# Attention with scores computed once, kept in a ring in SBUF, and a running maximum over keys

## What was changed

A chunk is now 256 queries, and a unit is two key tiles of 128 by two heads by 256 queries: 36 units per pair. TensorE computes the exact scores of a unit once, into one of two halves of four PSUM banks; ScalarE copies them to a ring of 14 units in SBUF; VectorE takes the running elementwise maximum over key tiles from PSUM. After a chunk's last unit the maximum is transposed on TensorE, reduced over keys, and spread back into PSUM. Eleven steps after its scores, a unit is shifted in the ring by VectorE, exponentiated in place by ScalarE, summed by GpSimd, and a step later weighed by TensorE. A PSUM half is free again when its maximum is taken, a ring place when its unit is weighed and summed. The rotation of the queries goes to GpSimd, and the low part is split there in two passes. The program is unrolled instead of looped over pairs. The input is loaded a second time for the residual instead of being kept, and the row sums are kept as two parts that are added at the end of a pair.

```diff
+CQ = 256
+NQ = S // CQ
+V0 = [c * (c + 1) // 2 for c in range(NQ + 1)]
+UN = V0[NQ]
+ADDS = 1 + sum(range(1, NQ))
+LEAD, RING = 11, 14
+FIRST_BLOCKS = [-8, -2, 4, 11]
+NEXT_BLOCKS = [-18, -11, -4, 7]
 G = 2
 NG = PAIRS // G
-LEAD = 23
...
-mp = sb(work, "mp", [P, 2, 2 * CB, NC])
-mrow = sb(work, "mrow", [P, 2 * CB])
-mhl = sb(work, "mhl", [P, 2, 2 * CB], BF16)
-MB = sb(work, "MB", [P, 3, 2, C])
-PT = sb(work, "PT", [P, 4, 2, C])
-acc = sb(work, "acc", [P, 2, 2, C])
+ring = sb(work, "ring", [P, RING, 2, 2, CQ])
+top = sb(work, "top", [P, 2, 2, CQ])
+acc = sb(work, "acc", [P, 2, 2, 2, CQ])
+mrow = sb(work, "mrow", [P, NQ, 4], F32R)
+identr = sb(work, "identr", [P, P], F32R)
...
+PROJECT_AT = {(FIRST_BLOCKS[k] if p == 0 else UN * p + NEXT_BLOCKS[k]): NC * p + k for p in range(PAIRS) for k in range(NC)}
+TURN_AT = {end_unit(n) + 1: n for n in range(CHUNKS)}
+SPREAD_AT = {max(end_unit(n) + 2, (first_unit(n - 1) + LEAD) if n else 0): n for n in range(CHUNKS)}
+SUM_AT = {end_unit(n) + LEAD + 1: n for n in range(CHUNKS)}
+STEPS = range(min(PROJECT_AT), TOTAL + LEAD + 2)
...
+        def scores(g):
+            p, c, i, n = unit(g)
+            if i == 0 and c % 2 == 0:
+                e.wait_ge(q_low, 2 * (NC * p + c // 2) + 2)
+            wait_half(e, "scores", g)
+            bank = half("scores", g)
+            qs = slice(CQ * (c % 2), CQ * (c % 2) + CQ)
+            for t in range(2):
+                out = ps[:, bank + t, :].rearrange("p (h q) -> p h q", h=2)
+                if i == c:
+                    t_.matmul(out[:, :, P * t:P * t + P], identb[:, :], maskb[:, :, :], start=True, stop=False, skip_group_check=True)
+                for hd in range(2):
+                    for k, (w, q) in enumerate(((0, QH), (0, QL), (1, QH))):
+                        last = t_.matmul(out[:, hd, :], K[hd][w][:, keys(i, t)], q[:, c // 2, hd, qs],
+                                         start=(k == 0 and i < c), stop=(k == 2), skip_group_check=(i == c))
+            last.then_inc(scored, 1)
+        def turn_maxima(n):
+            c = n % NQ
+            g = end_unit(n) - 1
+            wait_half(e, "turn", n)
+            e.wait_ge(max_done, g + 1)
+            bank = half("turn", n)
+            for hd in range(2):
+                for b in range(2):
+                    src = ring[:, g % RING, 0, hd, 0:P] if c == 0 and b == 0 else top[:, n % 2, hd, P * b:P * b + P]
+                    last = t_.transpose(ps[:, bank, P * (2 * hd + b):P * (2 * hd + b) + P], src, ident[:, :])
+            last.then_inc(turned, 1)
+        def spread_maxima(n):
+            e.wait_ge(row_max, n + 1)
+            if n >= 2:
+                e.wait_ge(shifted, end_unit(n - 2))
+            for k in range(4):
+                last = t_.matmul(ps[:, MB_BANK[n % 2], P * k:P * k + P], mrow[:, n % NQ, k:k + 1].to_broadcast([P, P]), identr[:, :],
+                                 start=True, stop=True)
             last.then_inc(max_spread, 1)
...
-        def max_pieces(p, w, last_pair):
-            for k in range(2):
-                d, c, i, hd, b, pc, key, width = piece(w, k)
-                if d and last_pair:
-                    return
-                if i == 0:
-                    e.wait_ge(q_high, job(p + d, c) + 1)
-                wait(e, piece_reduced, PIECES * p + 2 * w + k - 1)
-                diag = pc == c
-                last = t_.matmul(ps[:, N0 + k, 0:max(width, 2 * P)], QH[:, c, hd, P * b:P * b + P],
-                                 K[hd][0][:, key:key + max(width, 2 * P)], start=True, stop=not diag)
-                if diag:
-                    last = t_.matmul(ps[:, N0 + k, width - P:width], identb[:, :], maskb[:, 0, :], start=False, stop=True)
-                last.then_inc(piece_ready, 1)
...
+        def weigh_values(g):
+            p, c, i, n = unit(g)
+            e.wait_ge(probs_ready, g + 1)
+            if i == 0 and n >= 2:
+                e.wait_ge(out_copied, n - 1)
+            for t in range(2):
+                q0 = P if t and i == c else 0
+                for hd in range(2):
+                    last = t_.matmul(ps[64 * hd:64 * hd + 64, O_BANK[n % 2], q0:CQ], V[:, 2 * i + t, :], ring[:, g % RING, t, hd, q0:CQ],
+                                     start=(i == 0 and t == 0), stop=(i == c and t == 1))
+            last.then_inc(weighed, 1)
...
+        def maxima(g):
+            p, c, i, n = unit(g)
+            bank = half("scores", g)
+            a, b = (ps[:, bank + t, :].rearrange("p (h q) -> p h q", h=2) for t in range(2))
+            tile, best = ring[:, g % RING, 0, :, :], top[:, n % 2, :, :]
+            e.wait_ge(evicted, g + 1)
+            if i == 0:
+                if n >= 2:
+                    e.wait_ge(turned, n - 1)
+                q0 = 0 if c else P
+                v.tensor_tensor(best[:, :, q0:CQ], b[:, :, q0:CQ], tile[:, :, q0:CQ], ALU.max).then_inc(max_done, 1)
+                return
+            e.wait_ge(max_done, g)
+            v.tensor_tensor(best, a, best, ALU.max).then_inc(half_max, 1)
+            e.wait_ge(half_max, g - n)
+            q0 = P if i == c else 0
+            v.tensor_tensor(best[:, :, q0:CQ], b[:, :, q0:CQ], best[:, :, q0:CQ], ALU.max).then_inc(max_done, 1)
+        def row_maxima(n):
+            e.wait_ge(turned, n + 1)
+            if n >= NQ:
+                e.wait_ge(max_spread, n - NQ + 1)
+            v.reduce_max(mrow[:, n % NQ, :], ps[:, half("turn", n), :].rearrange("p (k x) -> p k x", k=4), AX.X).then_inc(row_max, 1)
...
+        def shift(g):
+            p, c, i, n = unit(g)
+            if i == 0:
+                e.wait_ge(max_spread, n + 1)
+            shifts = ps[:, MB_BANK[n % 2], :]
+            tile = ring[:, g % RING, :, :, :]
+            if i < c:
+                both = tile.rearrange("p t h q -> p t (h q)")
+                v.tensor_tensor(both, both, shifts.unsqueeze(1).to_broadcast([P, 2, 2 * CQ]), ALU.subtract).then_inc(shifted, 1)
             else:
+                a, b = tile[:, 0, :, :], tile[:, 1, :, P:CQ]
+                per_head = shifts.rearrange("p (h q) -> p h q", h=2)
+                v.tensor_tensor(a, a, per_head, ALU.subtract)
+                v.tensor_tensor(b, b, per_head[:, :, P:CQ], ALU.subtract).then_inc(shifted, 1)
...
-        def reduce_pieces(p, w, last_pair):
-            for k in range(2):
-                d, c, i, hd, b, pc, key, width = piece(w, k)
-                if d and last_pair:
-                    return
-                e.wait_ge(piece_ready, PIECES * p + 2 * w + k + 1)
-                v.reduce_max(mp[:, c % 2, hd * CB + b, pc:pc + 1], ps[:, N0 + k, 0:width], AX.X).then_inc(piece_reduced, 1)
...
+        for s in STEPS:
+            if is_unit(s - 1):
+                maxima(s - 1)
+            if s in TURN_AT:
+                row_maxima(TURN_AT[s])
+            if s in PROJECT_AT:
+                copy_abs_odd(PROJECT_AT[s])
+            if is_unit(s - LEAD):
+                shift(s - LEAD)
...
+        def high_part(b):
+            p, k = divmod(b, NC)
+            e.wait_ge(abs_copied, b + 1)
+            e.wait_ge(abs_copied_odd, b + 1)
+            e.wait_ge(q_full, 2 * (b + 1))
+            if p:
+                e.wait_ge(scored, UN * (p - 1) + V0[2 * k + 2])
+            e.activation(QH[:, k, :, :], Qf[:, :, :], ACT.Copy).then_inc(q_high, 1)
+        def evict(g):
+            e.wait_ge(scored, g + 1)
+            if g >= RING:
+                e.wait_ge(weighed, g - RING + 1)
+                e.wait_ge(probs_summed, adds_through(g - RING))
+            bank = half("scores", g)
+            e.activation(ring[:, g % RING, :, :, :].rearrange("p t h q -> p t (h q)"), ps[:, bank:bank + 2, :], ACT.Copy).then_inc(evicted, 1)
+        def exponentials(g):
+            p, c, i, n = unit(g)
+            tile = ring[:, g % RING, :, :, :]
+            e.wait_ge(shifted, g + 1)
+            if i < c:
+                e.activation(tile, tile, ACT.Exp, scale=SCALE).then_inc(probs_ready, 1)
+            else:
+                e.activation(tile[:, 0, :, :], tile[:, 0, :, :], ACT.Exp, scale=SCALE)
+                e.activation(tile[:, 1, :, P:CQ], tile[:, 1, :, P:CQ], ACT.Exp, scale=SCALE).then_inc(probs_ready, 1)
...
+        for s in STEPS:
+            if s in PROJECT_AT:
+                copy_rope(PROJECT_AT[s])
+                copy_abs(PROJECT_AT[s])
+            if is_unit(s):
+                evict(s)
+            if s - 4 in PROJECT_AT:
+                high_part(PROJECT_AT[s - 4])
+            if is_unit(s - LEAD):
+                exponentials(s - LEAD)
+            if s in SUM_AT:
+                copy_output(SUM_AT[s])
...
+        def cosines(b):
+            k = b % NC
+            e.wait_ge(tables_landed[k], 16)
+            e.wait_ge(rope_copied, b + 1)
+            if b:
+                e.wait_ge(q_full, 2 * b)
+            e.tensor_tensor(RC[:, :], RF[:, :], ropeT[:, 0, C * k:C * k + C], ALU.mult).then_inc(rope_mul, 1)
+        def sines(b):
+            k = b % NC
```

(250 more changed lines are left out.)

345 lines of the change are left out of this document (77 added, 268 removed).

## What the kernel has to compute

```python
q = jnp.concatenate([q_nope, q_pe], axis=-1)
k = jnp.concatenate([k_nope, k_rope], axis=-1)
scores = jnp.einsum('bqhd,bkhd->bhqk', q, k) * scale
causal = jnp.tril(jnp.ones((seq_len, seq_len), bool))
scores = jnp.where(causal[None, None], scores, -jnp.inf)
probs = jax.nn.softmax(scores.astype(jnp.float32), axis=-1).astype(q.dtype)
out = jnp.einsum('bqhk,bkhv->bqhv', probs, v).reshape(bs, seq_len, H * VDIM)
return out @ wo.T
```

## The kernel as it stood

| what | value |
|---|---|
| median of 3 runs | 1436.52 us (1432.25 to 1438.62) |
| span of the profiled execution | 1434.8 us |
| PE busy | 1297.5 us (90%) |
| DVE busy | 1042.8 us (73%) |
| POOL busy | 802.3 us (56%) |
| ACT busy | 559.4 us (39%) |

### Its profile

One profiled execution on the slowest core, in us unless ns is written; L12 is line 12 of the kernel. 1 busy time (PEld: TensorE's weight loads), 2 busy tenths in 40 slices (PEclk: granted clock), 3 DMA queues, 4 the chain that ended last, 5 costly groups with the idle time before them and its releaser, 6 DMA issues. The chain is left out here.

```text
span 1434.8 us, 19758 instructions
## 1 busy us (share of the span) xinstructions
PE 1297.5 (90%) x6512; PEld 795.0 (55%) x6512; DVE 1042.8 (73%) x1513; ACT 559.4 (39%) x728; POOL 802.3 (56%) x409
## 2 busy tenths in 40 slices
PE   6657999999999899999999999999999999678898
PEld 5644555455555455555555554545454554477787
DVE  4757888777877787778777887787787874555642
ACT  2443334343443444344343443434343434343432
POOL 2502557566766676577656756676567667623300
PEclk8887999999999999999999999999999999898999
DMA  9430000000000000000000000000000030385000
GB/s 264 158 107 23 15 15 16 8 32 16 15 8 30 15 15 22 15 15 15 23 23 15 7 23 23 15 7 30 15 22 7 16 96 8 107 244 120 0 16 30
DMA packets 39851, 59.18 MB, mean 41 GB/s; under 512 B 10128, under 2 KB 17936, under 8 KB 39552
## 3 DMA queue, kind: packets, MB, share of 16 engines
q1 hardware_dynamic: 38288, 56.57, 13.0%
q10 hardware_dynamic: 1120, 1.84, 0.4%
q0 software_dynamic: 400, 0.21, 0.1%
HBM read 35.01 MB, written 15.20 MB: 35 GB/s over the span
## 5 line engine op out<-in xcount | busy, mean ns | idle before, releaser
L1104 POOL TENSOR_TENSOR acc<-acc,PT 128x1024 f32<-128x1024 f32 (+3 forms) x288 | 587.3, 2039 | 294.4 <-ACT PT L1048 284.5
L971 DVE TENSOR_TENSOR PT<-ps,MB 128x1024 f32<-128x1024 f32 (+1 forms) x320 | 339.2, 1060 | 229.2 <-PE ps L857 150.7
L1048 ACT ACTIVATE PT<-PT 128x1024 f32<-128x1024 f32 (+1 forms) x320 | 297.6, 931 | 429.1 <-DVE PT L971 428.4
L947 DVE TENSOR_REDUCE mp<-ps 128x1 f32<-128x512 f32 (+3 forms) x640 | 358.5, 600 | 17.1 <-PE ps L838 12.6
L870 PE MATMUL ps<-PT,KN 128*64 128x512 f32 (+3 forms) x1280 | 305.1, 555 | 3.0 <-ACT Osb L1040 2.0
L857 PE MATMUL ps<-QH,k_hi 128*128 128x512 f32 (+2 forms) x640 | 281.9, 440 | 0.0
L838 PE MATMUL ps<-k_hi,QH 128*128 128x512 f32 (+2 forms) x640 | 220.6, 415 | 61.1 <-DVE mp L947 48.9
L857 PEld LDWEIGHTS ps<-QH,k_hi 128*128 128x128 f32 x640 | 123.5, 193 | 225.3 <-DVE PT L971 117.2
L857 PE MATMUL ps<-QL,k_hi 128*128 128x512 f32 (+2 forms) x640 | 237.5, 371 | 0.0
L857 PE MATMUL ps<-QH,k_lo 128*128 128x512 f32 (+2 forms) x640 | 237.2, 371 | 0.0
L838 PEld LDWEIGHTS ps<-k_hi,QH 128*128 128x128 f32 x640 | 114.5, 193 | 123.3 <-DVE mp L947 81.3
(11 more groups left out here) (182 smaller groups left out, 1444.9 us busy)
## 6 DMA issues: line engine op xcount, KB each, us to landing
RS<-RF SPq DMA_DIRECT2D x64, 128.0 KB, 2.1
o_scratch<-Osb SPq DMA_DIRECT2D x32, 256.0 KB
outputs_first<-o_scratch SPq DMA_DIRECT2D x16, 512.0 KB, 8.9
RB<-r_scratch SPq DMA_DIRECT2D x32, 256.0 KB, 8.1
X<-in_L_attn_x_dram SPq DMA_DIRECT2D x4, 512.0 KB, 9.7
WO<-in_L_attn_wo_dram SPq DMA_DIRECT2D x1, 2048.0 KB, 14.8
wq_scratch<-WQ SPq DMA_DIRECT2D x1, 2048.0 KB, 7.3
WS<-wq_scratch SPq DMA_DIRECT2D x8, 256.0 KB, 2.7
```

What stands on the lines that cost most here:

```text
L947: v.reduce_max(mp[:, c % 2, hd * CB + b, pc:pc + 1], ps[:, N0 + k, 0:width], AX.X).then_inc(piece_reduced, 1)
L971: v.tensor_tensor(PT[:, u % 4, :, x0:C], ps[:, b:b + 2, x0:C], MB[:, MB_SLOT[c], :, x0:C], ALU.subtract).then_inc(shifted, 1)
L1048: e.activation(PT[:, u % 4, :, x0:C], PT[:, u % 4, :, x0:C], ACT.Exp, scale=SCALE).then_inc(probs_ready, 1)
L1104: e.tensor_tensor(a, a, pt, ALU.add).then_inc(probs_summed, 1)
```

## Measured

The kernel now needs 1.1% more time.

The changed kernel takes 1451.78 us (median of 4 runs, 1449.24 to 1455.82) against 1437.57 us before. The ratio is 1.011, with a 95% interval of 1.008 to 1.014: about 1% slower, where 1310 us was forecast.

The account below looks back on a forecast made before the run. Four engines at 90 to 102 us a pair, TensorE fullest, plus stalls were to make about 118 us; eight pairs save 8 x 19.5 = 156 us, fill and drain return some 30, giving 1310 us, range 1235 to 1400.

Parts of the forecast that it names:

- stalls bring a pair to about 118 us: Four engines at 90 to 102 us a pair, chained through two PSUM halves and a ring, stall to about 118 us.
- the wait of the split: ScalarE's split into high parts waits for GpSimd's rotation; named among the chained waits, with no size of its own.
- its way to end slower (144 us a pair): Waits do not overlap: 4 us a unit where GpSimd's rotation holds up ScalarE's evictions; kernel about 1510 us; slower 0.08.
- the prediction's own prices: On GpSimd, a full sum takes 2.42 us and a rotation or split pass about 1.25 us.
- The prices of three engines: Busy time per pair: VectorE 93 us, ScalarE 90 us, GpSimd 98 us.
- TensorE was forecast at 102: TensorE's pair: scores 50 us, value matmuls 30, and turning, spreading, column sums, masks and projections an estimated 22.
- Its value matmuls: TensorE's value matmuls stay as before at 30 us a pair, from 61.1 us in some two pairs.
- Its scores: TensorE's score matmuls at an estimated 0.12 us each, twelve in 1.4 us, 50 us per pair.
- Fill and drain: Eleven steps of fill and drain at the kernel's ends give back some 30 us of the 156 saved.
- 137.5 us for a pair before: A head pair before the change, from its 28 full steps coming 57 times in 280 us; eight pairs about 1100 us.

## Looking back

### Why the prediction was wrong

Each pair's queries are projected in four blocks, three of them during the pair before. For each block, ScalarE and VectorE copy the projection out of PSUM (the copies), GpSimd rotates the rotary features (the turn), ScalarE takes the high parts (the split), and GpSimd takes the low parts in two passes (the low passes). A step is one unit's place in the engines' programs.

- **The main cause of the measured 1451.78 us is where the hand-overs between GpSimd and ScalarE stand in their programs, not how much work there is.** ScalarE's split of the rotated queries stands one step behind GpSimd's turn, and the next block's copies one step behind GpSimd's low passes wherever blocks are seven steps apart. GpSimd comes to each only behind a sum of up to 2.4 us, ScalarE works in order, and the evictions and exponentials behind its wait hold up all engines. With the same passes on the same engines, the split two steps later, the low passes in that step and the blocks nine steps apart (in what follows: with the hand-overs moved), the kernel took 1279.63 us: 172 us less.
- **The step that failed is the sentence that stalls bring a pair to about 118 us.** A pair took 142.2. The 118 was a guess of some 16 us on top of the fullest engine. The trace shows some 23 us a pair in ScalarE's waits for GpSimd alone: in 280 us, about two pairs, 30.4 us ahead of the split and 15.5 us ahead of the copies. The prediction named the wait of the split, even as its way to end slower (144 us a pair), and gave slower 0.08. The wait follows from the order of the programs: a sum and two adds, at the prediction's own prices, are 2.42 + 1.25 + 1.25 = 4.9 us of GpSimd between hand-over and use, against a step of 3.3 us (118 in 36 steps).
- **The prices of three engines held, TensorE's did not.** Forecast for a pair: VectorE 93, ScalarE 90, GpSimd 98. Measured in 140 us, nearly one pair: 90, 82 and 95. TensorE was forecast at 102; with the hand-overs moved it is busy for 113 of a pair's 117.4 us (matmul ends are modelled). Its value matmuls were put at 30 us a pair from a row that holds only the widest of them; all widths took 76.4 us in the same 280 us before, 38 a pair, and 37 after. Its scores took 61 us and not 50, although inside a group they start 0.12 us apart, as estimated. So the 118 comes close to the 117.4 by luck: its parts were 102 of work and 16 of stalls, and those measured are 113 and 4.
- **Dropping the second scores and the maximum pass does pay,** by the 11% that the kernel with moved hand-overs gains over the one before. In the changed kernel the whole gain is spent on waits and on what follows from them.
- **Part of the 172 us is TensorE's clock.** With the same instructions, TensorE was busy for 120.4 us a pair in the changed kernel, at a granted clock of 0.94 to 0.95, and for 113.0 with the hand-overs moved, at 1.00. So the clock is an estimated 7 at most of the 25 us that a pair gained. It fell after the waits and stayed up without them; no run changes it by itself.
- **The other end of the sum was mis-sized too.** Fill and drain were to give back 30 us. Counted by the first and the last eviction, and before by the first and the last shift, the changed kernel takes 232 us from the last unit to the end against 201, but begins 24 us earlier (at 110.3 against 134.0), so they give back 7. From the first unit to the last it takes 1108 us against 1099.5.
- **The slower way, 144 us a pair, was priced too high at 1510 us:** it too took 30 us for fill and drain, and it took 137.5 us for a pair before, read from counts in a window, where a pair takes 139.9.
- **Moving the rotation to GpSimd was not the cause.** Put back on VectorE at the same steps, the kernel took 1444.91 us; with the hand-overs moved as well, 1293.3. On VectorE it delays the maximum that frees a PSUM half instead, and the copies' wait for GpSimd's low passes stays.
- The Trainium skill, "TensorE: Matmul & The Clock Gate", in its opening table, calls the queues of ScalarE, VectorE and GpSimd strictly first in, first out. The trace agrees: an exponential whose shift ended at 674.28 us started at 678.59, behind a split that waited 5.74 us.

### What to carry to other kernels

When a pass moves to another engine, work out for each consumer when that engine will have got to it: the time of what stands ahead of it in its program, plus its own, against the steps between hand-over and use. In this kernel one step of slack was too little, because the producer was busy for most of a step and the consumer's wait stood in front of work that feeds the producer. Busy sums below the step time say nothing of this; the trace shows it as a wait that recurs once per block. Here the cure was to move the consumer in its program, not the work.

### What the runs showed of the hardware that was not expected

TensorE's clock falls after such stalls, and the time after them grows. In the changed kernel eight value matmuls that followed a wait of 5.59 us of TensorE took 1.98 us; eight before the wait, and eight at 684.74 us, took 1.08. The granted clock was 1.00 from 664 to 678 us, 0.50 from 680 to 682, which is the lower of its two levels, 1.2 GHz, and 1.00 again from 685 to 692. With the split two steps later, the low passes in that step and the blocks nine steps apart, it was 1.00 from 200 to 1000 us. A pair of the changed kernel (window and its length; busy us and count of PE, PEld, DVE, ACT, POOL; granted clock; DMA share and GB/s):

```profile
384.50:527.60 143.10, 120.88 (x890) 89.42 (x892) 90.09 (x123) 82.41 (x101) 95.25 (x64) 0.94 0.05 18
```

A pair of the kernel with the hand-overs moved, with the same instructions (same columns):

```profile
465.20:582.60 117.40, 113.00 (x890) 84.51 (x892) 89.43 (x123) 82.28 (x100) 95.63 (x64) 1.00 0.07 22
```

In the kernel whose blocks are nine steps apart, with the split as in the changed one, two pairs with the same instructions differ by the clock (same columns):

```profile
372.20:505.40 133.20, 116.08 (x890) 86.79 (x892) 89.64 (x123) 82.49 (x101) 95.57 (x64) 0.97 0.06 19
640.80:780.80 140.00, 123.19 (x890) 91.60 (x891) 89.59 (x123) 82.16 (x100) 95.32 (x64) 0.90 0.06 19
```

The busy times of VectorE, ScalarE and GpSimd agree within 0.4 us, and the pair at 0.90 is 6.8 us longer; TensorE is busy 7.1 us longer in it.

The adds of the rotation, with both inputs in SBUF, have no fixed price on VectorE. With the rotation there at the changed kernel's steps, the second add of a block took 0.68 us at least and 2.85 us at most; with the hand-overs moved, all 32 took 0.68. On GpSimd the same add took 1.25 to 1.29 us. The Trainium skill, "SBUF — State Buffer", "Who interferes with whom", says that a VectorE instruction with two SBUF inputs contends with a GpSimd one that reads SBUF. The traces agree, and show which of the two waits. In the two kernels with the rotation on VectorE, 46 of the 128 adds took over 0.70 us. Every one of them began while a GpSimd add of probabilities was running, and ended 0.54 to 0.56 us after that one's end. The other 82 took at most 0.69 us, among them 20 beside which a GpSimd pass began only after they had, and one begun 0.11 us before a GpSimd add ended. So it was not the overlap that made an add long, but a GpSimd add that had begun first and went on.
